# Routing groups of a mixture-of-experts kernel: new group ends, four placed inside the attention

### What is the reference?

```python
def moe(x, router_w, router_b, W1, b1, W2, b2, W3, b3):
    logits = x @ router_w + router_b
    topv, topi = jax.lax.top_k(logits, TOP_K)          # TOP_K = 2
    topw = jax.nn.softmax(topv, axis=-1)
    comb = jnp.einsum('bsk,bske->bse', topw, jax.nn.one_hot(topi, N_EXPERTS))
    h1 = jnp.einsum('bsd,edf->ebsf', x, W1) + b1[:, None, None, :]
    h2 = jnp.einsum('bsd,edf->ebsf', x, W2) + b2[:, None, None, :]
    eo = jnp.einsum('ebsf,efd->ebsd', h2 * jax.nn.silu(h1), W3) + b3[:, None, None, :]
    return jnp.einsum('bse,ebsd->bsd', comb, eo)
h = x + attention(rms_norm(x, norm1_w), Wq, Wk, Wv, Wo)
h = h + moe(rms_norm(h, norm2_w), router_w, router_b, W1, b1, W2, b2, W3, b3)
```

### What was edited?

The ends of the routing groups move from tiles 8, 17, 24, 28, 32, 35 to 8, 16, 22, 27, 30, 35. Four groups in place of three are chosen, placed, normalised and weighted within the attention's rounds, at rounds given by a table. In the seam, tile 34 is turned and projected beside tiles 31 to 33. Tiles 33 and 34 get residual buffers of their own (`hur` has four in place of two), loaded without a wait; the ring of finished tiles shrinks from 28 to 27 to make room. Last, the order of the seam's work on TensorE, ScalarE and VectorE is rewritten, and the squared-mean step `scale` of the next group stands at other points of GpSimd's list. The core of the diff:

```diff
 ZR = 7
-GROUPS = ((0, 8), (8, 17), (17, 24), (24, 28), (28, 32), (32, 35))
-RING = 28
+GROUPS = ((0, 8), (8, 16), (16, 22), (22, 27), (27, 30), (30, 35))
+CHOOSE = ((9, 10, 11, 12), (17, 18, 19, 20), (23, 23, 24, 24), (28, 28, 28, 28))
+INSIDE = len(CHOOSE)
+RING = 27
 CAP = ROWS + R
...
 
+def hu_slot(c):
+
+    return c % 2 if c < NT - 2 else c - NT + 4
+
+
 def hu_loaded(c):
 
-    return 16 * sum(hu_loads(n) for n in range(c % 2, c + 1, 2))
+    return 16 * sum(hu_loads(n) for n in range(c + 1) if hu_slot(n) == hu_slot(c))
 
...
 
-    return GROUPS[n][1] + 1 + (part if n < 2 else part // 2)
+    return CHOOSE[n][part]
 
 
 def norm_at(i):
 
     lo, hi = [g for g in GROUPS if g[0] <= i < g[1]][0]
-    return hi + 1 + (i - lo if hi < 17 else (i - lo) // 2)
+    return hi + 1 + (i - lo if hi < 16 else (i - lo) // 2) if hi < 27 else hi + 2 + (i - lo) // 3
 
...
         sq = carve(region_c, 128, D)
-        hur = [carve(region_c, 128, 2 * D) for s in range(2)]
+        hur = [carve(region_c, 128, 2 * D) for s in range(4)]
         resc = [carve(region_c, 128, D) for s in range(2)]
...
                     store_r(NGRP // 2 - 1)
-                load_hu(n)
+                if n < NT - 2:
+                    load_hu(n)
+                if n == NT - 4:
+                    load_hu(NT - 2)
+                    load_hu(NT - 1)
                 if 2 * n + 36 <= FILLS:
                     for k in range(2 * n + 36, min(2 * n + 38, FILLS + 1)):
                         fill(k)
-                if n == NT - 2:
+                if n == NT - 3:
                     load_tail(TAILS[-1])
...
             z_back(30, bank[3][:, D:2 * D]).then_inc(z_tr, 1)
-            taken(NT - 5)
-            places(3, psB).then_inc(g_pre, 1)
             pe.wait_ge(z_ev, 1)
             z_project(bank[4][:, 0:D], at[0][:, 0:D]).then_inc(z_mm, 1)
             z_project(bank[5][:, 0:D], at[0][:, D:2 * D]).then_inc(z_mm, 1)
             pe.wait_ge(z_ev, 2)
             z_project(bank[0][:, 0:D], at[1][:, 0:D]).then_inc(z_mm, 1)
             z_route(bank[0][:, 256:256 + E], at[1][:, D:2 * D]).then_inc(z_rt, 1)
+            z_turn(34, bank[2][:, 0:D]).then_inc(z_tr, 1)
+            taken(NT - 5)
+            places(4, psB).then_inc(g_pre, 1)
             z_back(31, bank[6][:, 0:D])
             z_back(32, bank[6][:, D:2 * D]).then_inc(z_tr, 1)
+            pe.wait_ge(z_ev, 3)
+            z_project(bank[4][:, 0:D], at[0][:, 0:D]).then_inc(z_mm, 1)
             z_back(33, bank[7][:, 0:D]).then_inc(z_tr, 1)
-            pe.wait_ge(z_ev, 3)
-            z_route(bank[3][:, 0:E], at[0][:, 0:D])
-            z_route(bank[3][:, E:2 * E], at[0][:, D:2 * D])
             pe.wait_ge(z_ev, 4)
-            z_route(bank[3][:, 2 * E:3 * E], at[1][:, 0:D]).then_inc(z_rt, 1)
-            z_turn(34, bank[2][:, 0:D]).then_inc(z_tr, 1)
+            z_route(bank[3][:, 0:E], at[1][:, 0:D])
+            z_route(bank[3][:, E:2 * E], at[1][:, D:2 * D])
+            z_back(34, bank[6][:, 0:D]).then_inc(z_tr, 1)
             pe.wait_ge(z_ev, 5)
-            z_project(bank[4][:, 0:D], at[0][:, 0:D]).then_inc(z_mm, 1)
-            z_back(34, bank[6][:, 0:D]).then_inc(z_tr, 1)
+            z_route(bank[3][:, 2 * E:3 * E], at[0][:, D:2 * D]).then_inc(z_rt, 1)
+            pe.wait_ge(z_ev, 6)
+            z_route(bank[5][:, 0:E], at[0][:, 0:D]).then_inc(z_rt, 1)
             pe.wait_ge(z_pl, 1)
-            places(4, psB).then_inc(g_pre, 1)
-            pe.wait_ge(z_ev, 6)
-            z_route(bank[5][:, 0:E], at[1][:, 0:D]).then_inc(z_rt, 1)
-            places(5, bank[7]).then_inc(g_pre, 1)
+            places(5, psB).then_inc(g_pre, 1)
             pe.wait_ge(g_acc, len(GROUPS))
...
             z_copy(2, bank[3][:, :], at[1][:, :])
-            numbers(3)
+            weights(4)
             c_square(31)
             c_square(32)
             act.wait_ge(z_mm, 2)
-            z_copy(3, bank[6][:, :], at[0][:, :])
+            z_copy(3, bank[2][:, 0:D], at[0][:, 0:D])
+            numbers(4)
+            act.wait_ge(z_mm, 3)
+            act.wait_ge(z_rt, 1)
+            z_copy(4, bank[6][:, :], at[1][:, :])
+            c_copy(27)
             c_square(33)
-            act.wait_ge(z_mm, 3)
-            z_copy(4, bank[7][:, 0:D], at[1][:, 0:D])
-            for i in range(*GROUPS[3]):
-                c_copy(i)
-            act.wait_ge(z_rt, 2)
-            z_copy(5, bank[2][:, 0:D], at[0][:, 0:D])
+            z_copy(5, bank[7][:, 0:D], at[0][:, D:2 * D])
+            c_copy(28)
             c_square(34)
-            z_copy(6, bank[6][:, 0:D], at[1][:, 0:D])
-            weights(4)
-            numbers(4)
-            for i in range(*GROUPS[4]):
-                c_copy(i)
+            act.wait_ge(z_mm, 4)
+            z_copy(6, bank[6][:, 0:D], at[0][:, 0:D])
+            c_copy(29)
             weights(5)
             numbers(5)
             for i in range(*GROUPS[5]):
                 c_copy(i)
-            for n in range(3):
+            for n in range(INSIDE):
                 act.wait_ge(s_out[n], 32 * (GROUPS[n][1] - GROUPS[n][0]))
...
                 for i in range(lo, hi):
-                    if n == 2 and i == lo + 3 or n in (3, 4) and i == lo:
+                    if n == 3 and i == lo or n == 4 and i == lo + 1:
                         scale(n + 1)
                     pool.wait_ge(c_img, i + 1)
                     for k in range(2):
                         nc.gpsimd.indirect_dma_start(
                             out=xs_d[:, :], out_offset=bass.IndirectOffsetOnAxis(ap=slot_u[:, k, i:i + 1], axis=0),
                             in_=img[:, ring(i), k, :], in_offset=None).then_inc(s_out[n], 16)
-                if n < 2:
+                if n < 3:
                     scale(n + 1)
...
 
-                for n in range(len(GROUPS) - 3):
+                for n in range(INSIDE):
                     for part in range(4):
                         if c == choose_at(n, part):
                             choose(n, part)
                     if c == place_at(n):
                         weigh(n)
-                for part in range(4):
-                    if c == choose_at(3, part):
-                        choose(3, part)
-                for i in range(24):
+                for i in range(GROUPS[INSIDE][0]):
                     if c == norm_at(i):
...
                 dve.wait_ge(z_mm, at_mm)
-                dve.wait_ge(c_hu[i % 2], hu_loaded(i))
+                dve.wait_ge(c_hu[hu_slot(i)], hu_loaded(i))
                 for n, (lo, hi) in enumerate(GROUPS):
                     if lo <= i - RING < hi:
                         dve.wait_ge(s_out[n], 32 * (hi - lo))
-                v.tensor_tensor(img[:, ring(i), 0, 0:D], ps, hur[i % 2][:, D:2 * D], ALU.add).then_inc(c_h2, 1)
-                c_result(i)
-
-            place_in(3, psB)
+                v.tensor_tensor(img[:, ring(i), 0, 0:D], ps, hur[hu_slot(i)][:, D:2 * D], ALU.add)\
+                 .then_inc(c_h2, 1)
+
+            for part in range(4):
+                choose(4, part)
             z_sum(31, bank[4][:, 0:D], 1)
+            z_sum(32, bank[5][:, 0:D], 2)
+            place_in(4, psB)
             dve.sem_inc(z_pl, 1)
-            place(3)
-            z_sum(32, bank[5][:, 0:D], 2)
-            total(3)
-            weigh(3)
+            place(4)
+            weigh(4)
             dve.wait_ge(z_rt, 1)
             z_sum(33, bank[0][:, 0:D], 3)
             cd(v.tensor_copy(lg[:, 30, :], bank[0][:, 256:256 + E]))
-            for i in range(*GROUPS[3]):
-                c_norm(i)
+            c_result(31)
+            c_result(32)
+            c_norm(27)
+            z_sum(34, bank[4][:, 0:D], 4)
+            total(4)
+            c_norm(28)
+            c_norm(29)
+            c_result(33)
+            c_result(34)
             dve.wait_ge(z_rt, 2)
             cd(v.tensor_copy(lg[:, 31:34, :], bank[3][:, 0:3 * E].rearrange("p (t e) -> p t e", e=E)))
-            choose(4, 0)
-            choose(4, 1)
-            z_sum(34, bank[4][:, 0:D], 4)
-            choose(4, 2)
-            choose(4, 3)
-            place_in(4, psB)
-            place(4)
-            total(4)
-            weigh(4)
-            for i in range(*GROUPS[4]):
-                c_norm(i)
             dve.wait_ge(z_rt, 3)
             cd(v.tensor_copy(lg[:, 34, :], bank[5][:, 0:E]))
             for part in range(4):
                 choose(5, part)
-            place_in(5, bank[7])
+            place_in(5, psB)
             place(5)
+            weigh(5)
+            c_norm(30)
             total(5)
-            weigh(5)
-            for i in range(*GROUPS[5]):
+            for i in range(31, 35):
                 c_norm(i)
```

More of the change, by code:

```diff
@@ L398, in program @@
         c_in = sem("c_in")
-        c_hu = [sem(f"c_hu{s}") for s in range(2)]
+        c_hu = [sem(f"c_hu{s}") for s in range(4)]
         c_tr, c_ev, c_mm, c_h2, c_b1, c_sq, c_x2, c_img, c_res = (
@@ L567, in load_hu @@
             def load_hu(c):
-                s, g = c % 2, PAIRS[c]
```

(31 more changed lines are left out.)

### Where does the old version spend its time?

The page is one execution under the profiler, slowest core; times in us unless marked ns, Lnnn a source line. Parts: engine busy times, 40 slices in busy tenths (PEclk is TensorE's granted clock), DMA queues, the critical chain, the costliest instruction groups (busy, mean ns, idle before and its releaser), DMA issues.

```text
span 1491.7 us, 30430 instructions
## 1 busy us (share of the span) xinstructions
PE 1357.5 (91%) x10047; PEld 1238.4 (83%) x10047; DVE 1188.1 (80%) x2607; ACT 912.7 (61%) x2475; POOL 495.4 (33%) x616
## 2 busy tenths in 40 slices
PE   7789998864999999999459999999999999999997
PEld 5466666643789888888359999999999999999997
DVE  0399999994677888888667888888888888888885
ACT  2333444332566666665347787777877777877775
POOL 1267788865000031053512212222222222222222
PEclk9899999987899999999579999999999999999998
DMA  3523666554342132132367786776877777777772
GB/s 118 121 95 129 226 224 232 210 179 114 130 167 60 47 100 76 50 121 86 112 225 226 218 253 206 208 228 211 249 222 206 223 226 223 240 207 210 233 225 60
DMA packets 150267, 257.12 MB, mean 172 GB/s; under 512 B 24786, under 2 KB 106336, under 8 KB 150112
## 3 DMA queue, kind: packets, MB, share of 16 engines
q1 hardware_dynamic: 135664, 235.83, 47.7%
q0 software_dynamic: 14448, 19.35, 7.7%
HBM read 175.18 MB, written 79.95 MB: 171 GB/s over the span
## 4 chain that ended last, share of the span: by engine, by line
PE 68%; DVE 19%; ACT 3%; issue 2%; DMA 1%; POOL 1%; SPq 0%; POOLq 0%; DVEq 0%; ACTq 0%
PE bank L1059 32%; PE bank L1087 15%; DVE mem L1669 5%; DVE mem L1644 3%; DVE sc L1648 3%; PE bank L824 3%; PE bank L846 3%; PE bank L834 2%; DVE mem L1674 2%; PE bank L920 2%; PE bank L803 2%; PE bank L1051 1%; PE bank L787 1%; PE bank L808 1%; PE bank L871 1%
## 5 line engine op out<-in xcount | busy, mean ns | idle before, releaser
L1059 PE MATMUL bank<-xmh,w12h 128*128 128x256 f32 (+1 forms) x1344 | 378.9, 282 | 1.4 <-DVE xml L2077 1.4
L1059 PE MATMUL bank<-xmh,w12l 128*128 128x256 f32 (+1 forms) x1344 | 379.1, 282 | 0.0
L1059 PE MATMUL bank<-xml,w12h 128*128 128x256 f32 (+1 forms) x1344 | 379.0, 282 | 0.0
L1582 POOL DMA_INDIRECT out_rows<-mem,idm x77 | 122.8, 1595 | 433.4 <-ACT mem L1433 399.0
L1059 PEld LDWEIGHTS bank<-xmh,w12h 128*128 128x128 f32 x1344 | 258.7, 192 | 1.8 <-DVE xml L2077 1.8
L1059 PEld LDWEIGHTS bank<-xml,w12h 128*128 128x128 f32 x1344 | 258.7, 192 | 0.0
L1059 PEld LDWEIGHTS bank<-xmh,w12l 128*128 128x128 f32 x1344 | 258.6, 192 | 0.0
L1400 ACT ACTIVATE mem<-bank,mem 128x256 f32<-128x256 f32 (+1 forms) x336 | 153.3, 456 | 161.1 <-issue 107.0
L2101 DVE SCALAR_TENSOR_TENSOR mem<-bank,mem 128x256 f32<-128x256 f32 (+1 forms) x336 | 154.4, 459 | 107.8 <-ACT mem L1400 107.7
L2077 DVE TENSOR_TENSOR w12l<-w,w12h 128x512 fp32r<-128x512 f32 x336 | 218.4, 692 | 9.3 <-ACT w12h L1420 9.2
L1420 ACT CAST w12h<-w 128x512 fp32r<-128x512 f32 x336 | 191.9, 623 | 14.5 <-DMA w<-in_w 14.4
(11 more groups left out here) (236 smaller groups left out, 2853.0 us busy)
## 6 DMA issues: line engine op xcount, KB each, us to landing
w<-in_w SPq DMA_DIRECT2D x84, 1024.0 KB, 6.9
w3s<-in_w SPq DMA_DIRECT2D x42, 1024.0 KB, 6.2
xs_d<-zero SPq DMA_DIRECT2D x44, 903.0 KB, 6.8
mem<-xs_d SPq DMA_DIRECT2D x35, 258.0 KB, 2.8
hu_d<-mem SPq DMA_DIRECT2D x35, 256.0 KB, 3.2
mem<-hu_d SPq DMA_DIRECT2D x64, 128.0 KB
mem<-in_xp SPq DMA_DIRECT2D x19, 384.0 KB
mem<-in_b SPq DMA_DIRECT2D x42, 128.0 KB, 6.4
```

The lines of the kernel that those rows point to most:

```text
L1059: last = pe.matmul(ps, w[c], x[c], start=(q == 0), stop=(q == len(parts) - 1))
L1582: nc.gpsimd.indirect_dma_start(out=out_f[:, :], out_offset=bass.IndirectOffsetOnAxis(ap=idm[s][m][:], axis=0), in_=ym[s][:, m], in_offset= ...
```

### How long did it take before?

| | before |
|---|---|
| time, median of 3 runs | 1491.15 us (1489.53 to 1492.83) |
| profiled execution, its own time | 1493.47 us |
| its span in the profile | 1491.7 us |
| PE / DVE / ACT / POOL busy, share of the span | 91% / 80% / 61% / 33% |
| indirect scatters into `xs_d` | 70, mean 996 ns |

### What was expected?

The prediction took GpSimd's row scatters to bound the seam between attention and experts. Scatters gain 7.5 us, the attention is charged 1.5 us: net 6 us, 1485.0 us, range 1481.0 to 1490.0.

### Did it help?

Change in run time: +0.35%.

| | before | after |
|---|---|---|
| time, median | 1492.69 us (five runs) | 1497.78 us (five runs) |
| ratio to before, 95% interval | | 1.0035 (1.0024 to 1.0045) |
| span of the profiled execution | 1491.7 us | 1497.3 us |

The change made the kernel about 5 us slower. The first place to look is the seam, where the gain was forecast. These lines of the timeline after the change answer to the earlier trace rows: VectorE's sum of tile 29 (the addition of its residual), the first scatter of the new fourth group, the sum of tile 30, the last within the attention's rounds, tile 34's sum, the last group's norm, its first scatter, and the last scatter of all.

What follows compares the result with a forecast made beforehand.

Steps and rivals of the forecast that it cites:

- what the attention pays: Attention: placement, weighting and normalisation of three more tiles net, VectorE already busy 18.73 of 20 us; charged 1.5 us.
- The named rival: Last attention rounds: VectorE so full that the attention ends 8 us or more later, about 1495 us; slower had 0.12.
- The gain in the seam: Seam between attention and experts: scatters end near 745.5 against 753.1, a gain of 7.5 us.
- The fourth group's scatters: Seam, GpSimd: slots come with tile 29's sum step at 704.86, so scatters from about 709, filling GpSimd's idle gap.
- the last group's first scatter: Seam, GpSimd: with the last group's norm started at about 725.5, its first scatter comes at about 733.
- Tile 34's sum: Seam: made beside the other tiles without waiting for a buffer, estimated at 722 against 726.30 before.
- The last scatter: Seam, GpSimd: ten scatters of the last group end near 745.5, against 753.1 before.
- One reading of the prediction: Seam, kernel before: last group's norm to its first scatter read as 733.67 to 741.40.
- The net gain: Whole kernel: 7.5 us gained by the scatters, less 1.5 us charged to the attention, net 6 us.

### Why was the prediction wrong?

**The main cause of the measured outcome.** The new group ends left only two rounds between placing group 1 (tiles 8 to 15) and choosing group 2 (tiles 16 to 21): GpSimd's first scatter of group 1 came at 626.48, and VectorE stood before the choice at 642.28, 15.8 us later. GpSimd needed 21.9 us, until 648.35, because it issued all sixteen scatters before it came to the norm that the choice needs. VectorE idled 6.17 us for it and TensorE 7.02 us behind VectorE; TensorE's granted clock then fell to 0.50, and the next round took 15.57 us instead of 10.88. Tile 30's sum, the last of the attention's rounds, came at 721.74 us, against 711.28 with the norm moved ahead of the last eight scatters: 10.5 us. That one move took the kernel from 1497.78 to 1487.69 us (1.0035 and 0.9961 of the kernel before). With the norm left behind all sixteen scatters, but group 1 chosen and placed two rounds earlier, the wait was gone too and the kernel took 1488.47 us.

**The step that failed: what the attention pays.** The prediction charged the attention 1.5 us for more placing, weighting and normalising, judged by how busy VectorE was. Busy time was the wrong measure. The work itself cost nothing that shows: with the wait gone, tile 30's sum is 0.75 us earlier than before the change. The cost was a wait between engines that the old group ends had just avoided, with 0.76 us to spare. The sum could have been made beforehand from the trace of the kernel before: sixteen scatters of 1.26 us are 20.2 us, and the norm behind them takes another 1.85 (660.93 to 662.78, for seven tiles), while two rounds, from tile 21's sum to tile 23's, took 20.65 us (622.94 to 643.59) and were not free for it from end to end: the first scatter came 4.65 us after the sum of the round in which its group was placed (638.32 and 633.67). The prediction checked GpSimd's list only in the seam, not where the earlier groups had moved.

**The named rival.** The prediction's way to a slower time was VectorE so full in the last rounds that the attention ends 8 us late, at 1495 us. The size was near, the mechanism was not. From tile 26's sum to tile 30's it took 34.78 us before and 34.29 after, so the last rounds did not slow down; the loss was all there by tile 24's sum, 11.90 us late.

**The gain in the seam was real, hidden, and smaller than forecast.** The prediction expected the last scatter to gain 7.5 us. With the wait removed by moving the norm ahead of the last eight scatters, the forecast can be checked on the trace. The timeline of GpSimd in that run:

```profile
708.11 1.10 POOL L1565 DMA_INDIRECT xs_d<-mem,slot_u  x1 [0.18 <-issue]
...
722.88 0.96 POOL L1565 DMA_INDIRECT xs_d<-mem,slot_u  x1 [2.28 <-ACT mem L1303]
...
725.50 1.20 POOL L1553 TENSOR_TENSOR rms<-mse,half 128x5 f32<-128x5 f32 x1
726.90 1.09 POOL L1565 DMA_INDIRECT xs_d<-mem,slot_u  x1 [0.20 <-issue]
...
733.63 1.01 POOL L1565 DMA_INDIRECT xs_d<-mem,slot_u  x1 [1.78 <-ACT mem L1303]
```

The fourth group's scatters were forecast from 709 and begin at 708.11; the last group's first scatter was forecast at 733 and comes at 733.63. Tile 34's sum was forecast at 722 and comes at 721.56. The last scatter is over at 746.65 (issued at 745.69), forecast 745.5, or 747.0 with the 1.5 us charged to the attention. That the times agree so well is in part luck. Counted from tile 29's sum, the way to the last scatter became 5.43 us shorter (41.85 against 47.28), not 7.5, and tile 29's sum came 1.02 us earlier than before the change, not 1.5 us later: two errors, of 2.1 and 2.5 us, that offset each other. What the forecast of the seam left out are the two idle gaps of 2.28 and 1.78 us before the fifth and the last group. The first of them goes back to the load of the last tile's rows. The chain of waits of the same run:

```profile
715.03 2.92 DMA mem<-ar_d
717.96 0.04 issue
718.00 0.44 PE bank L696 x2
718.44 0.01 PE bank L912
...
718.56 0.19 DVE slotv L1886
```

TensorE turns tile 34 (line 696) ahead of the fifth group's counting (line 912), and so that group's slots wait for a transfer they do not need. Putting the two in the other order was not tried. In the same chain that transfer waits for the store of the attention's last rows, which stands in SyncE's list behind the residual loads that the change brought forward for tiles 33 and 34 (706.11 to 708.71). The first of these stores was issued 5.43 us after tile 29's sum, against 4.18 in the kernel before. No run moves those loads.

One reading of the prediction was wrong without harm. It took 733.67 to 741.40 in the kernel before as the way from the last group's norm to that group's first scatter. The scatter at 741.40 is the sixth of the eight of the group ahead; the last group's first came at 745.82. But ScalarE had begun to copy the last group's rows at 740.30, so the 7.7 us were about what the preparation took, and with the wait removed the way measured 8.13 us (725.50 to 733.63).

**The rest of the difference.** With the wait removed the experts start 6.93 us sooner (756.68 against 763.61), yet the span is only 5.8 us shorter. In the chain of that run the first 96 up-projections take longer than in the chain of the kernel before, 13.06 us:

```profile
756.68 14.45 PE bank L1070 x96
```

Both begin at a granted clock of 0.50, and the clock rises later in that run. These are the windows of the kernel before and of the run with the wait removed, in this order:

```profile
764.00:768.00 4.00, 4.00 (x26) 4.00 (x26) 2.56 (x5) 2.79 (x5) 0.00 (x0) 0.68 0.84 295
760.00:764.00 4.00, 4.00 (x25) 4.00 (x24) 2.47 (x5) 3.27 (x7) 0.00 (x0) 0.65 1.02 411
```

An estimate from these means is that the clock rose 2.9 us after the experts' first matmul in the kernel before and 6.1 us after it with the wait removed. With group 1 chosen two rounds earlier instead, the experts started at 756.92 and the same matmuls took 13.59 us, so an earlier start does not explain it; why the clock rose so late in the one profiled execution was not settled. The net gain was forecast as 6 us, and without the wait the kernel gained 5.67 (1493.36 to 1487.69 us). The forecast 1485.0 us would then have been off by 2.7 us; as the change stood it was off by 12.8.

### What carries over to other kernels?

When a group boundary moves, list for every engine what stands in its queue between the new producer and the consumer, and compare that time with the rounds that are left; do it for all groups, not only for those the change is about. A short computation that another engine waits for belongs ahead of a run of long transfers, not behind it. A wait that reaches TensorE should be priced with the round at lower clock behind it, here 4.28 to 4.69 us.

### What did the runs show of the hardware that was not expected?

With the norm placed after twelve scatters, a wait of 1.44 us on VectorE, 1.95 us of idle time on TensorE, was enough in the profiled execution for the granted clock to fall from 1.00 to 0.50 in the middle of an attention that otherwise keeps TensorE nearly full, and the round behind it took 4.28 us longer. After 7.02 us of idle time, in the changed kernel, it took 4.69 us longer. With the norm after eight scatters TensorE idled 0.62 us at the same place and the clock stayed at 1.00. The Trainium skill, in "TensorE: Matmul & The Clock Gate", Part 1, says that the gate sets the clock by how busy TensorE has recently been. The traces agree: 0.50 behind the two long gaps, 1.00 behind the short one.

GpSimd's scatters and its arithmetic are one list: in the changed kernel the norm began 0.07 us after the sixteenth scatter had ended (646.57 to 646.64), although its input was there ten microseconds earlier, for when placed after eight scatters it began at 636.34. The Trainium skill, in the same page under "Architectural detail: the array is 16× 32×32, not 1× 128×128", says that each of the cores that make up GpSimd (the Q7) takes its work strictly first in, first out. The trace, which shows GpSimd as one engine, agrees.

The way from tile 30's sum to the last scatter took 36.13 us in the changed kernel and 34.41 us with the wait removed, although nothing was changed there. Most of this is tile 30's sum itself, which came 6.19 us after tile 29's in the first case and 7.44 us in the second and does not stand on the chain of waits: from tile 29's sum the ways are 42.32 and 41.85 us. In the chain the remaining difference is the landing of the last store of attention rows, which the load of the last tile's rows waits for: 4.62 us after its issue against 3.75 us; the load itself then took 2.54 us against 2.92. Why the store landed later was not settled.
